# A back matrix of 28 row tiles instead of 29 in a graph network's fused kernel

## The diff under test

The last eight chunks' own rows leave the 29th row tile. They go to partitions 125, 126 and 127 of the first three tiles of destination nodes (3 + 3 + 2 rows), so a block has 28 row tiles; `back`, `hb`, `block_in` and the zeros shrink with it. Eight small operations of GpSimd compute the new cells of these chunks. Their eight rows of `h_tab` are gathered into `spare` (in place of the gather for the 29th tile) and copied by three small transfers into the spare partitions of `hb`. The back product takes the tiles in the order 3 to 27, then 0, 1, 2, the last three with up to 128 rows.

```diff
--- before.py
+++ after.py
@@ -22,7 +22,10 @@
 LEAD = 4
 HW = D + 1
 WA = D + HEADS + 1
-NB = NT + (EC + 127) // 128
+NB = NT + EC // 128
+SPARE = 128 - TN
+EXTRA = EC % 128
+OWN = [min(SPARE, EXTRA - t * SPARE) for t in range(NT) if t * SPARE < EXTRA]
 BP = EC // 4
 HALF_B = 28
 DUMP = NT * 128 * NB * TN
@@ -198,7 +201,7 @@
         back_w = sb("back_w", [128, EC])
         stage_bp = sb("stage_bp", [128, 2, HALF_B], I32)
         stage_bw = sb("stage_bw", [128, 2, HALF_B])
-        first_i = sb("first_i", [128, NB - NT], I32)
+        first_i = sb("first_i", [128, NB - NT + 1], I32)
         upto = sb("upto", [128, 128])
         disorder = sb("disorder", [1, 1], I32)
 
@@ -1286,6 +1289,13 @@
                 c(g.tensor_scalar(turn[:], turn[:], float(TN - 128 * row), None, ALU.mult))
                 c(g.tensor_scalar(own[:], item_no[0:BP, :], float(row), float(NT * TN), ALU.mult, ALU.add))
                 c(g.tensor_tensor(own[:], own[:], turn[:], ALU.add))
+                c(g.tensor_scalar(turn[:], item_no[0:BP, :], -float(EC - EXTRA), 0.0, ALU.add, ALU.max))
+                floor(c, turn[:], turn[:], SPARE, 0.333)
+                c(g.tensor_scalar(turn[:], turn[:], float(TN - SPARE * row), None, ALU.mult))
+                c(g.tensor_tensor(own[:], own[:], turn[:], ALU.add))
+                c(g.tensor_scalar(turn[:], item_no[0:BP, :], -float(EC - EXTRA - 1), 0.0, ALU.add, ALU.max))
+                c(g.tensor_scalar(turn[:], turn[:], 1.0, float(TN * row - NB * TN), ALU.min, ALU.mult))
+                c(g.tensor_tensor(own[:], own[:], turn[:], ALU.add))
                 pool.wait_ge(s_row, 16)
                 c(g.tensor_scalar(chunks(bd), f[:, :, :, 0], float(N - 1), None, ALU.min))
                 c(g.tensor_scalar(chunks(bs), f[:, :, :, 1], float(N - 1), None, ALU.min))
@@ -1321,10 +1331,10 @@
             def firsts_out(pool):
                 pool.dma_start(first_tab.rearrange("(i q) -> i q", q=4), firsts_i[:]).then_inc(s_fi, 16)
                 pool.wait_ge(s_fi, 16)
-                for t in range(NB - NT):
+                for t in range(NB - NT + 1):
                     n = min(128, EC - t * 128)
                     pool.dma_start(first_i[0:n, t:t + 1], first_tab[t * 128:t * 128 + n].rearrange("(p o) -> p o", o=1)).then_inc(s_fi, 16)
-                pool.wait_ge(s_fi, 16 + 16 * (NB - NT))
+                pool.wait_ge(s_fi, 16 + 16 * (NB - NT + 1))
 
             def vector(dve):
                 c = Chain(dve, sem("bk_vc"))
@@ -1839,6 +1849,8 @@
                 self.total = sb(name + "_total", [TN, D], F32, scope)
                 self.cols = sb(name + "_cols", [128, 2 * KD, TN], F32, scope)
                 self.res = sb(name + "_res", [TN, 2, 2 * D], F32, scope)
+                self.spare = sb(name + "_spare", [EXTRA, D], F32, scope)
+                self.s_spare, self.s_placed = sem(name + "_spare"), sem(name + "_placed")
                 self.s_spread, self.s_summed, self.s_turned, self.s_cols, self.s_product, self.s_taken, self.s_bounds, self.s_bias = (
                     sem(name + k) for k in ("_spr", "_sum", "_tr", "_cols", "_prod", "_res", "_bnd", "_bias"))
                 self.s_h, self.s_stored = ([sem(name + f"_{k}{b}") for b in range(2)] for k in ("h", "w"))
@@ -1847,6 +1859,9 @@
                 def _(sp):
                     for b in range(2):
                         sp.sem_inc(self.s_stored[b], 16)
+                    sp.wait_ge(self.s_spare, 16)
+                    for t, n in enumerate(OWN):
+                        sp.dma_start(hb[TN:TN + n, t * HW:t * HW + D], self.spare[t * SPARE:t * SPARE + n, :]).then_inc(self.s_placed, 16)
 
                     def load(m, b, r):
                         if not (isinstance(m, int) and m < 2):
@@ -1866,6 +1881,8 @@
                 return self
 
             def bounds(self, pool):
+                nc.gpsimd.indirect_dma_start(self.spare[:], None, h_tab,
+                                             bass.IndirectOffsetOnAxis(ap=first_i[0:EXTRA, NB - NT:NB - NT + 1], axis=0)).then_inc(self.s_spare, 16)
                 for q in range(NB - NT):
                     nc.gpsimd.indirect_dma_start(hb[:, (NT + q) * HW:(NT + q) * HW + D], None, h_tab,
                                                  bass.IndirectOffsetOnAxis(ap=first_i[:, q:q + 1], axis=0)).then_inc(self.s_bounds, 16)
@@ -1913,12 +1930,16 @@
                     pe.wait_ge(s_block[b], r * 16 + 16)
                     pe.wait_ge(self.s_summed, m + 1)
                 for t in range(k * NB // slots, (k + 1) * NB // slots):
-                    high = TN if t < NT else 128
+                    first, final = t == 0, t == NB - 1
+                    t = (t + len(OWN)) % NB
+                    high = TN + OWN[t] if t < len(OWN) else TN if t < NT else 128
                     if begin and t == NT:
                         pe.wait_ge(self.s_bounds, 16 * (NB - NT))
+                    if begin and t == 0:
+                        pe.wait_ge(self.s_placed, 16 * len(OWN))
                     last = nc.tensor.matmul(bank[4][0:TN, 0:HW], block_in[0:high, b, t * TN:(t + 1) * TN], hb[0:high, t * HW:(t + 1) * HW],
-                                            start=(t == 0), stop=(t == NB - 1))
-                    if t == NB - 1:
+                                            start=first, stop=final)
+                    if final:
                         last.then_inc(self.s_spread, 1)
 
             def close_part(self, pe, m, b, r, k):
```

## What the kernel has to compute

```python
h = (feat - mean) * rsqrt(var + EPS) * gamma + beta            # 3125 x 256
feat_in, feat_out = h @ W_in + b_in, h @ W_out + b_out
a_in  = segment_sum(feat_in[src]  * iw[:, None], dst, 3125)    # 50000 edges, sorted by dst
a_out = segment_sum(feat_out[dst] * ow[:, None], src, 3125)
xi = concat(a_in, a_out) @ W_x2i + b_x2i;  hh = h @ W_h2h
...                                                            # gates, new h
```

## The kernel as it stood

| | |
|---|---|
| time, median of three | 2500.25 us |
| profiled execution | 2497.47 us, span 2495.2 us |
| busy: TensorE, VectorE, ScalarE, GpSimd | 1862.2, 1595.8, 456.8, 1676.7 us |
| back matmuls (L1919) | 1450 records, 377/379/792 ns (min/median/max), first at 1801.9 us, last at 2394.2 us |
| wait of TensorE for the first `block_in` | 36.2 us, once |
| fill of `back` with zeros | 25 transfers of 1812.5 KB, issued from 32.0 to 107.6 us, median 47.1 us to landing |
| loads of `block_in` | 25 of 1812.5 KB, median 8.6 us to landing |

### Its profile

One profiled execution on the slowest core, in us unless ns is written; L12 is line 12 of the kernel. 1 busy time (PEld: TensorE's weight loads), 2 busy tenths in 40 slices (PEclk: granted clock), 3 DMA queues, 4 the chain that ended last, 5 costly groups with the idle time before them and its releaser, 6 DMA issues. The chain is left out here.

```text
span 2495.2 us, 43899 instructions
## 1 busy us (share of the span) xinstructions
PE 1862.2 (75%) x8957; PEld 1219.3 (49%) x8958; DVE 1595.8 (64%) x5110; ACT 456.8 (18%) x1851; POOL 1676.7 (67%) x1759
## 2 busy tenths in 40 slices
PE   2976753766666665561898999885399999999985
PEld 1436652444444443450333333333178778778752
DVE  6679986777777776783555555556345555555555
ACT  1400003555555554000000000002000000000013
POOL 2527776777777776776777777777676666666632
PEclk9755555777878888555655555566699999999999
DMA  8988841333333331870333333332455555555523
GB/s 283 380 292 164 159 76 45 105 105 106 106 105 105 106 99 52 230 209 15 105 105 105 104 104 105 105 105 64 128 175 194 169 198 190 168 195 193 168 94 116
DMA packets 141713, 351.54 MB, mean 141 GB/s; under 512 B 40221, under 2 KB 60885, under 8 KB 135112
## 3 DMA queue, kind: packets, MB, share of 16 engines
q0 software_dynamic: 73536, 166.29, 22.9%
q1 hardware_dynamic: 58336, 175.80, 22.8%
q10 hardware_dynamic: 9738, 8.49, 1.4%
HBM read 283.63 MB, written 66.82 MB: 140 GB/s over the span
## 5 line engine op out<-in xcount | busy, mean ns | idle before, releaser
L1059 POOL DMA_INDIRECT ag_rowb<-z_tab,ag_ixb x832 | 789.9, 949 | 269.2 <-issue 222.4
L1163 DVE TENSOR_TENSOR acc<-acc,bank 125x261 f32 (+2 forms) x1248 | 527.2, 422 | 477.2 <-PE bank L1211 434.9
L1211 PE MATMUL bank<-ag_rowb,ag_selb 128*125 128x257 f32 (+1 forms) x1664 | 702.1, 521 | 107.2 <-DVE ag_selb L1143 45.0
L1211 PEld LDWEIGHTS bank<-ag_rowb,ag_selb 128*125 128x125 f32 x1664 | 348.9, 240 | 442.1 <-DVE ag_selb L1143 274.5
L1059 POOL DMA_INDIRECT ag_rowb<-h_tab,ag_ixb x416 | 400.0, 962 | 194.8 <-issue 109.8
L1486 POOL DMA_INDIRECT back<-stage_bw,stage_bp x392 | 404.0, 1031 | 132.4 <-issue 121.6
L1919 PE MATMUL bank<-hb,block_in 125*125 125x257 f32 (+1 forms) x1450 | 374.7, 381 | 36.2 <-DMA block_in<-back 36.2
L1215 PE MATMUL bank<-ag_scl,ag_selb 128*125 128x261 f32 x832 | 292.3, 505 | 55.8 <-DVE acc L1163 22.4
L1919 PEld LDWEIGHTS bank<-hb,block_in 125*125 125x125 f32 (+1 forms) x1450 | 272.1, 188 | 81.4 <-DMA block_in<-back 37.0
L1215 PEld LDWEIGHTS bank<-ag_scl,ag_selb 128*125 128x125 f32 x832 | 193.4, 249 | 135.3 <-DVE ag_selb L1146 63.3
L910 PE MATMUL bank<-s_part,es_sel_o 125*128 125x100 bf16 (+1 forms) x2496 | 154.8, 233 | 118.3 <-DVE es_e L892 49.5
(11 more groups left out here) (301 smaller groups left out, 1608.2 us busy)
## 6 DMA issues: line engine op xcount, KB each, us to landing
back<-zero SPq DMA_DIRECT2D x25, 1812.5 KB, 47.1
block_in<-back SPq DMA_DIRECT2D x25, 1812.5 KB, 8.6
es_rows_l<-row_local SPq DMA_DIRECT2D x104, 256.0 KB
es_rows_o<-row_other SPq DMA_DIRECT2D x104, 256.0 KB
ag_rowb<-z_tab,ag_ixb POOLq DMA_INDIRECT x832, 2.8
ag_rowb<-h_tab,ag_ixb POOLq DMA_INDIRECT x416, 2.8
back<-stage_bw,stage_bp POOLq DMA_INDIRECT x392
gate_tab<-base_res SPq DMA_DIRECT2D x25, 250.0 KB
```

The source lines that it names most:

```text
L1059: nc.gpsimd.indirect_dma_start(rows[:, k % RB, 0:D], None, table, bass.IndirectOffsetOnAxis(ap=ix[:, k:k + 1], axis=0)).then_inc(s_rows[k ...
L1163: nc.vector.tensor_tensor(o, o, bank[k % BANKS][0:TN, 0:W], ALU.add).then_inc(s_added, 1)
L1211: nc.tensor.matmul(o[:, 0:W], sel[:, k % RING, :], rows[:, k, 0:W], start=True, stop=True).then_inc(s_product, 1)
```

## On the chip

About level: a run takes 0.34% less time than it did.

The changed kernel takes 2489.52 us (median of six, 2486.86 to 2493.23) against 2499.9 us for six runs of the kernel before. The ratio is 0.9966 with a 95% interval of 0.9956 to 0.9976: 0.34% or 8.5 us less, between 6.0 and 11.0 us (the difference of the medians is 10.4 us). The profiled execution took 2493.23 us, span 2491.5 us.

A forecast was written before the change was run, and what follows sets the result against it. The prediction took TensorE to bound the last aggregation. One matmul less in each of 25 turns gave 11 us, smaller zeros and blocks 0.5 us, additions nothing: 2488.7 us, range 2484.5 to 2492.5.

The forecast's parts named there:

- That TensorE bounds the last aggregation, and GpSimd doesn't: Last aggregation, 1850 to 2350 us: TensorE busy all 500 us, GpSimd 332.81; turns of 23.3 us against 20.2 for 16 gathers.
- The price of a matmul: Last aggregation: 0.86 ns a column, 0.44 us a matmul, 11 us over 25 turns; the turn falls to 22.9 us.
- That what is added is hidden: Eight GpSimd operations, some 2 us, fit a 6.12 us wait; the gather replaces another; copies have some 20 us of first turn.
- the smaller zeros and blocks: Early stage and first block's wait: zeros and blocks shrink by 1/29, given 0.5 us together.
- The feared way to the other side: First turn: copies behind two block loads land late, TensorE stands 15 us, about 2504 us; slower by over 0.2% given 0.02.

## Review

### Why the prediction was right on the gain and wrong on what was added

**The main cause.** The kernel is faster because TensorE, the limit of the last aggregation, has one matmul of 257 columns less in each of 25 turns (a turn is 16 gathers with their products and one block of the back product). With that matmul left out and nothing else touched, the old kernel went from 2500.42 to 2488.84 us (ratio 0.9957); with the smaller matrix and the matmul put back, the changed kernel took 2503.55 us (ratio 1.001). So the gain is the matmul's; whatever the smaller matrix saves is less than what its layout costs.

**That TensorE bounds the last aggregation, and GpSimd doesn't,** was right. TensorE was busy for 500.00 of 500 us at a granted clock of 1.00 before and after. Even with four matmuls left out, turns of 21.68 us still stood above the 20 us that 16 gathers need at 1.25 us, and there was no wait in the long stretch.

**The price of a matmul,** 0.44 us from the columns that pass in a stretch, 11 us in all, was right: turns went from 23.42 to 22.96 us in the changed kernel, to 22.98 with one matmul left out of the old one and to 21.68 with four left out, so 0.434 us each, 10.9 us over 25 turns. The Trainium skill, page "FP8 and Floating Point Precision", section "TensorE Precision Notes", says that true float32 takes four passes through the array; 4 times 257 columns at 2.4 GHz would be 0.428 us, an estimate from that page, and the measured 0.434 us agrees. The 379 ns of one record would have given 0.76 us for the pair: the throughput was the right price, as the records overlap.

**That what is added is hidden** was the step that failed: the prediction put the added GpSimd operations, gather and copies at nothing. The eight GpSimd operations cost nothing (they ended 2.83 us before their data came), and TensorE never waited for the copies. But the copies took the place of the first two loads of `h` rows in the sync queue, and these had delayed the first gathers: the first four landed after 5.0 to 5.9 us before, and after 2.8 us now. So TensorE starts its first product 8.04 us after GpSimd's first gather instead of 11.13, and the first turn ends when fewer sets of 128 gathered rows are in stock, 3 instead of 6. The load of the third block (block 2) starts at that moment, and the gather issued with it reaches TensorE only 7.7 us later. TensorE waits 4.62 us in the second turn, where it had waited 0.19, and then runs for a while at a lower clock: the second turn takes 29.60 us, the later ones 22.96. The changed layout with 29 matmuls per block shows the price: ratio 1.001, about 2.5 us, with an interval from 0.25 to 5 us. The cause shows in the old layout too: with only those two loads of `h` rows issued later, it waited 3.29 us in its second turn and took 2501.47 us against 2498.5 (ratio 1.0014, 1.0005 to 1.0023).

**The sum.** The matmul alone measured 10.75 us and the layout gave about 2.5 back: 8.25 us, beside 8.5 measured (ratio 0.9966). The prediction had 11.5 us, of it 0.5 us for the smaller zeros and blocks, which no run shows as time saved: TensorE's wait for the first block fell from 36.16 to 35.61 us, but it then waited for gathered rows. 2489.52 us lies inside its range, near its 2488.7, but that it is only 0.8 us off is partly luck: by the ratio the gain is 3 us less than forecast, and the missed step, at 2.5 us, is smaller than the scatter of the runs (2486.86 to 2493.23 us).

**The feared way to the other side,** copies landing late and TensorE standing 15 us in the first turn, did not happen: the copies were issued 6 us after the first gather, and the three tiles with the copied rows were reached without a wait. The loss came one turn later, behind the load of a block, which the change had made only smaller.

**What stays open.** In the changed kernel, putting the `h` loads back ahead of the copies cut the wait from 4.62 to 1.95 us, but the second block's product was done only 0.5 us sooner and the ratio stayed, 0.9964 against 0.9966; its interval, 0.9951 to 0.9978, is too wide to exclude a gain of 1 or 2 us. So the order of these loads is enough to make the loss in the old layout, but undoing it is not shown to win it back in the new one. With the old layout and 28 matmuls the second block's product was done 2.5 us sooner than that. Whether the smaller blocks or the gather of 8 rows in place of 128 hold the rest was not tried.

### What to carry to other kernels

Where one engine is busy for a whole stretch, price what is taken from it by its throughput in that stretch, not by the duration of one record, and multiply by the turns. Then look at the first turns apart: there the engines have no stock yet, and a transfer that moves in a queue can change which wait comes last, even if nobody waits for the transfer itself. Taking one part out of the old kernel, and putting it back into the new one, separates a gain of 0.4% from a loss of 0.1% that one comparison would have shown as a single number.

### What the runs showed of the hardware

- A large load holds up gathers of other queues: behind the load of a block of 1750 or 1812.5 KB (8.0 to 10.0 us to landing at the median of a profile), TensorE's last wait for rows in the second turn ended 7.4 to 8.3 us after the load's issue in all eight profiles, against a median of 2.8 to 2.9 us for a gather. With two loads of 125 KB issued ahead of them, the first four gathers of the items took 4.5 to 6.1 us to land, and 2.8 to 3.1 us where these loads came later. The Trainium skill, page "DMA: Bandwidth & Descriptors", section "Queues, rings and completion order", says that each DMA engine takes turns between the queues that have work, a whole packet at a time; that the gathers are slowed but come no later than a block's median landing fits this, and no run here shows the order of the packets.
- A wait of TensorE can cost more than its length: after 4.20 us without work, four records took 1.92 us where they take 1.03, and the granted clock was 0.51 from 1839.3 to 1842.8 us, the lower of its two levels, 1.2 GHz, and 1.00 from there to 1850 us. The second turn was 6.64 us longer than a later one, with 4.62 us of waits. After the wait of 0.42 us the next four records took the usual 1.03.
- A later start of the load did not help, as the stock of gathered rows did not grow meanwhile: with the load of the third block issued 3.3 us after the end of the first turn, the stock was 2.1 sets instead of 3.2 and the waits came to 3.77 us instead of 4.62.
